# TensorE's order within a head: routing columns, next convolution, low-rank products

## What was changed

In every head but the first, the order of TensorE's instructions changes; no instruction is added or left out.

- Before: first halves (chunks 0 to 3) of ranges 2, 0, 1; second half of range 2; next convolution and input product; two chunks of range 0; turn of `hw`; two chunks of range 0 and two of range 1; lora 2, lora 0; last two chunks of range 1; lora 1. (The last head differs a little.)
- After: first halves of ranges 2, 0; second half of range 2; next convolution and input product; second half of range 0; first half of range 1; turn of `hw`; second half of range 1; lora 2, 0, 1. The wait for bank 1 moves with its first half.

```diff
-                    for s in SEGS:
+                    for s in SEGS[:2]:
                         pe.wait_ge(out_ready[s], i)
                         linear(j, s, range(HALF))
                     pe.wait_ge(y_lo_ready[1], i + 1)
                     linear(j, 2, range(HALF, NC)).then_inc(h_done, 1)
                     next_products()
-                    last = isinstance(i, int) and i == H - 1
-                    linear(j, 0, range(HALF, NC if last else HALF + 2))
-                    if last:
-                        linear(j, 1, range(HALF, HALF + 2))
+                    linear(j, 0, range(HALF, NC))
+                    pe.wait_ge(out_ready[1], i)
+                    linear(j, 1, range(HALF))
                 turn_hw(i, 2 * t + 4 if j == 2 and t is not None else None)
                 if not first:
-                    if not last:
-                        linear(j, 0, range(HALF + 2, NC))
-                        linear(j, 1, range(HALF, HALF + 2))
-                    else:
-                        linear(j, 1, range(HALF + 2, NC))
+                    linear(j, 1, range(HALF, NC))
                 pe.wait_ge(hwt_lo_ready, i + 1)
                 if j == 1 and t is not None:
                     sum_k(t + 1)
-                lora(2)
-                lora(0)
-                if not first and not last:
-                    linear(j, 1, range(HALF + 2, NC))
-                lora(1)
+                for s in SEGS:
+                    lora(s)
```

## The computation

```python
# x: (128 batch, 64 heads, 1024 positions)
u_m = u * mask[:, None, :]
kernel = _get_kernel(log_dt, C, log_A_real, A_imag, Lq)      # (64, 1024)
y = irfft(rfft(u_m, 2*L) * rfft(kernel, 2*L))[..., :Lq]       # causal convolution of each head
y = (y + u_m * D[:, None]) * mask[:, None, :]

base = xf @ W_base.T + b_base                                 # 1024 -> 1024, xf = y
logits = xf @ W_router.T                                      # 8 experts
rw, sel = top_k(logits, 2); rw = softmax(rw)
w = einsum('tk,tke->te', rw, one_hot(sel))
h = einsum('td,erd->ter', xf, A)                              # 8 experts x rank 16
lora = einsum('ter,te,eor->to', h, w, B) * 2.0
out = x + base + lora
```

## Baseline

| | |
|---|---|
| time, median of 3 runs | 1205.85 us (1205.7 to 1206.08) |
| the profiled execution: time, span | 1203.94 us, 1202.2 us |
| TensorE busy | 1179.5 us (98%) |
| VectorE busy | 850.2 us (71%) |
| ScalarE busy | 643.3 us (54%) |
| GpSimd busy | 541.5 us (45%) |
| chain that ended last | PE 95%, of it the linear layer (L1068) 67% |
| longest waits of TensorE | 3.2 us, 3.1 us, 2.8 us, each once |

### Its profile

The page is one execution under the profiler, slowest core; times in us unless marked ns, Lnnn a source line. Parts: engine busy times, 40 slices in busy tenths (PEclk is TensorE's granted clock), DMA queues, the critical chain, the costliest instruction groups (busy, mean ns, idle before and its releaser), DMA issues.

```text
span 1202.2 us, 22983 instructions
## 1 busy us (share of the span) xinstructions
PE 1179.5 (98%) x6553; PEld 1138.6 (95%) x6553; DVE 850.2 (71%) x2454; ACT 643.3 (54%) x1560; POOL 541.5 (45%) x516
## 2 busy tenths in 40 slices
PE   6899999999999999999999999999999999999998
PEld 5789999999999999999999999999999999999998
DVE  7977767676676766767677676766767677676663
ACT  6755556455464554556455474554555455464450
POOL 1264544446364364544446364354534546354331
PEclk8999999999999999999999999999999999999999
DMA  6432332332432332332332432432332332423310
GB/s 251 137 121 84 116 124 73 121 122 69 127 116 74 127 119 71 126 117 73 126 115 76 127 110 81 126 104 86 125 103 88 125 102 90 126 99 92 126 41 35
DMA packets 96839, 128.36 MB, mean 107 GB/s; under 512 B 45616, under 2 KB 70960, under 8 KB 96816
## 3 DMA queue, kind: packets, MB, share of 16 engines
q1 hardware_dynamic: 96672, 127.56, 33.5%
q0 software_dynamic: 144, 0.52, 0.2%
HBM read 81.46 MB, written 33.69 MB: 96 GB/s over the span
## 4 chain that ended last, share of the span: by engine, by line
PE 95%; DVE 3%; ACT 1%; DMA 0%; issue 0%; SPq 0%; DVEq 0%; ACTq 0%
PE ps_base L1068 67%; PE ps_y L1054 7%; PE ps_base L1083 7%; PE ps_u L1044 7%; PE ps_y L1061 7%; DVE w_lo L782 1%; PE ps_h L1078 1%; DVE small L715 0%; DVE state L814 0%; DMA tab<-comb 0%; DVE theta L763 0%; DVE state L806 0%; DMA par<-in_prm_dram 0%; DVE small L707 0%; PE ps_h L1091 0%
## 5 line engine op out<-in xcount | busy, mean ns | idle before, releaser
L1068 PE MATMUL ps_base<-w_hi,y_hi 128*128 128x384 f32 x1512 | 516.7, 342 | 2.8 <-DVE slots L863 2.8
L1068 PE MATMUL ps_base<-w_lo,y_hi 128*128 128x384 f32 x1512 | 511.9, 339 | 0.0
L1068 PE MATMUL ps_base<-w_hi,y_lo 128*128 128x384 f32 x1512 | 511.3, 338 | 0.0
L1068 PEld LDWEIGHTS ps_base<-w_hi,y_hi 128*128 128x128 f32 x1512 | 284.0, 188 | 6.0 <-issue 3.1
L301 POOL TENSOR_TENSOR s_lo<-state,s_hi 128x384 fp32r<-128x384 f32 x126 | 163.6, 1299 | 274.9 <-ACT s_hi L557 272.4
L1068 PEld LDWEIGHTS ps_base<-w_hi,y_lo 128*128 128x128 f32 x1512 | 284.2, 188 | 0.0
L1068 PEld LDWEIGHTS ps_base<-w_lo,y_hi 128*128 128x128 f32 x1512 | 284.0, 188 | 0.0
L307 POOL TENSOR_TENSOR y_lo<-ym,y_hi 128x512 fp32r<-128x512 f32 x63 | 84.9, 1347 | 315.4 <-ACT y_hi L573 315.4
L814 DVE TENSOR_TENSOR state<-state,ps_y 128x128 f32<-128x128 f32 x384 | 110.1, 287 | 130.6 <-ACT ps_y L552 125.1
L551 ACT ACTIVATE ps_y<-state,tab 64x128 f32<-64x128 f32 x384 | 139.6, 364 | 114.3 <-DVE state L814 110.5
L573 ACT ACTIVATE y_hi<-ym 128x512 fp32r<-128x512 f32 x128 | 78.9, 633 | 145.6 <-DVE ym L819 145.6
(11 more groups left out here) (154 smaller groups left out, 1610.2 us busy)
## 6 DMA issues: line engine op xcount, KB each, us to landing
xt_slot<-in_xt_dram SPq DMA_DIRECT2D x64, 512.0 KB, 3.8
slots<-in_x_dram SPq DMA_DIRECT2D x64, 512.0 KB, 3.5
out_dram<-slots SPq DMA_DIRECT2D x63, 512.0 KB, 2.9
toep<-k_dram SPq DMA_DIRECT2D x64, 128.0 KB, 3.1
tab<-comb SPq DMA_DIRECT2D x126, 64.8 KB, 2.9
blocks<-comb SPq DMA_DIRECT2D x488, 8.0 KB, 1.8
w_words<-in_w_all_dram SPq DMA_DIRECT2D x8, 580.0 KB, 9.4
b_words<-in_b_dram SPq DMA_DIRECT2D x1, 512.0 KB, 13.2
```

The lines of the kernel that those rows point to most:

```text
L1068: mm = pe.matmul(ps_base[s][:, 0:SEG[s + 1] - SEG[s]], y[:, j % 2, c, :], w[:, c, SEG[s]:SEG[s + 1]], start=(c == 0 and n == 0), stop=(c = ...
```

## Timing with the edit

Change in run time: +4.0%.

The changed kernel takes 1252.99 us (median of 6 runs, 1252.81 to 1254.43) against 1205.81 us before: ratio 1.0396, 95% interval 1.0384 to 1.0408, so 47 us slower. Its profiled execution took 1254.28 us with a span of 1252.5 us.

The account below looks back on a forecast made before the run. The prediction took TensorE, 98% busy, to bound the kernel. Stalls of 2.4 to 3.0 us per group of four heads, in some 15 groups, made 36 to 45 us, less a little at both ends: 1245 us, within 1226 to 1264.

Parts of the forecast that it names:

- TensorE bounds the kernel, so a new order can only open waits: TensorE, 98% busy, waits for nothing in steady state; the change cannot save work, only open waits; faster had chance 0.04.
- The moves: Next head starts 6 products (1.05 us) sooner after the turn, next convolution 12 (2.1 us) sooner, turn 12 later behind it.
- The turn anchors a serial chain: ScalarE copies hw's turn, and only then, in its order, come the state steps, splits, late states and s_hi.
- What each head would lose: Stalls of TensorE given for each head of a group of four, together 2.4 to 3.0 us.
- for j = 1: GpSimd's tables stand ahead of s_lo, done 13.0 us after the turn, wanted at about 11.9; stall 1.1 to 1.3 us.
- For j = 0: In this head the angle steps stretch the states by 0.8 us; stall about 0.5 us.
- For a plain head: s_hi done 10.1 us after the turn, perhaps 0.2 sooner, wanted at 9.95; stall 0 to 0.2 us.
- For j = 2: The taps' split delays VectorE's first output sum to turn + 4.7 us; TensorE needs its bank at + 3.95; stall 0.7 to 0.9.
- The sum: Group stalls of 2.4 to 3.0 us over some 15 groups: 36 to 45 us, giving 1245 us; slower had chance 0.90.
- The stalls would not be made good: On TensorE each next turn follows the stalls, so their 2.4 to 3.0 us a group stay lost.
- The way to no loss: Routing ends over 1 us sooner, VectorE, ScalarE and GpSimd pull their chain forward equally: 1205.5 us; chance of same 0.06.

## Review

### Why the prediction was right, and where it was short

The main cause, of some 27 of the 47 us: the change shortened the way on TensorE from the turn of `hw` to the next convolution from 13.1 us to 10.0, while the operands of that convolution still come 9.9 to 13.0 us behind the turn. ScalarE begins the states from which they are made only after its copy of the turn. With the convolution alone moved 12 products (2.1 us) later the kernel took 1226.0 us against 1253.0; with the turn alone moved 18 products sooner, 1225.6 us. With TensorE's order left as changed, but ScalarE and VectorE doing the early state steps before they split the turn, it took 1212.4 us.

A second cause, of some 16 us: the low-rank products, now together, let the next head begin 9 products behind the taps' sum instead of 15, and TensorE waits once in four heads for bank 2: VectorE's first output sum, which frees it, stands behind VectorE's split of the taps' sum. Of the 1225.6 us with the turn moved sooner, 15.6 went when the low-rank products were spread as well: 1210.0 us. The last 5 us over the kernel before (1205.1 us beside these runs) stay with the sooner convolution and routing, and no marked wait explains them in full.

The losses of the single heads below are read from the intervals from one turn to the next in the middle of the run, each named by the head whose turn ends it. In the changed kernel they repeat from group to group within 0.05 us, apart from those at both ends of the run.

- **TensorE bounds the kernel, so a new order can only open waits.** Right. It was 98% busy and waited for nothing in the loop; the chain that ended last, 95% TensorE before, is 35% TensorE after. With the turn and the low-rank products back in place and only routing and the convolution sooner, the time was 1210.0 us against 1205.1: the sooner routing bought nothing that shows.
- **The moves.** The next head begins 6 products sooner after the turn and the convolution stands 12 sooner in the head, as forecast. The turn was said to stand 12 products later behind the convolution; by the diff it is 18, and the forecast's later 8.05 us counts 18. Measured in a plain head: 8.13 us (639.85 to 647.98), against 4.89 before.
- **The turn anchors a serial chain, through ScalarE's program order.** Right for the change. s_lo of the head with GpSimd's tables ended 13.02 us after the turn before and 13.04 after; s_hi of a plain head 10.10 before and 9.93 after, sooner by about the 0.2 us forecast. The anchor is order and not data: the reordering of ScalarE and VectorE cut ScalarE's idle time before its copy of the turn from 152.3 us to 14.5, and 40 us came back, some 10 of them at bank 2. By the Trainium skill, PSUM — Partial Sum Buffer, section Engine vs sequencer instructions, the queues of ScalarE, VectorE and GpSimd are strict FIFO (first in, first out). The trace agrees: ScalarE idled 2.34 us before the copy of the turn, from 645.95 us on, while the input product that its next instruction reads had been done since 643.91. The turn isn't the only anchor, though: with it moved 18 products sooner, ScalarE was still splitting y and copied it late, and the operands came 12.2 to 14.8 us behind it.
- **What each head would lose.** Forecast for j = 1 1.1 to 1.3 us, measured 1.32 (19.36 less 18.04). For j = 0 about 0.5, measured 0.59. For a plain head 0 to 0.2, measured 0.11, though its s_hi was in time: the trace shows small delays without a marked wait at the head's start and at the convolution's. For j = 2 0.7 to 0.9, measured 1.08 (19.38 less 18.30). Together 2.4 to 3.0 us a group forecast and 3.10 measured.
- **The sum, 1245 us against 1253.0 measured, inside 1226 to 1264.** The listed stalls add up to 2.3 to 2.9 us a group and not 2.4 to 3.0, so 34.5 to 43.5 us in 15 groups. Against their middle, 2.6, the group lost 0.5 us more, and over half of that is the term of bank 2's wait in head j = 2. There VectorE's first output sum ended at + 4.70 us behind the turn, as forecast; but TensorE was ready at + 3.87 and not 3.95, started at + 4.85, 0.98 us late (1.16 from the product before, where 0.18 is usual), and lost another 0.08 behind it. At s_lo the product started 1.09 us late, within the forecast, and the next one lost another 0.11. These small losses at and behind each wait were put at nothing.
- **The stalls would not be made good.** Right: 3.10 us times 15 groups is 46.5 us of 47.2. TensorE had no slack in which to catch up, and every next turn stood behind the stall.
- **The way to no loss, the whole chain pulled forward by the sooner routing.** It did not happen, and the changed kernel's trace shows the reason. VectorE did finish `hw` sooner, 3.4 to 4.4 us ahead of the turn instead of 2.1, but ScalarE waits for the turn in front of the states, so this only made its wait longer (152.3 us in all against 34.6).
- **One thing that I had not seen:** the taps' sum hangs on the place of the low-rank products. With them alone spread again, the sum came 6 products nearer to the turn, VectorE's 0.80 us of waiting for it vanished, and the kernel took 1239.8 us, 13 us less than the changed one; counting only the later use of the bank, I had expected 5.

### What to carry to other kernels

Where one engine is full and the others have slack, cost a new order by the distances on the full engine between what starts a chain and what uses its end, and compare them with the chain's length in the trace; here 10.0 and about 12 us stood against chains of 10.1 and 13.0 in the trace before. Read the chain's length again when its start is moved: moved sooner, it can hang on something else (it grew by 1.8 to 2.3 us here). Look at the idle time of an engine that isn't the bottleneck for what stands behind it in its program order: work there that needs nothing of the awaited result is tied to it all the same. The idle time itself is no measure of the loss: with 115.8 us of it and with 4.4 the kernel took the same 1226 us. If a full engine must be reordered, move the producer's independent work ahead of the wait first; that alone made the same TensorE order 40 us cheaper, though not faster than the kernel before.

### What the runs showed of the hardware

A product that had waited for its operands delayed TensorE by more than the wait in the profile: 1.20 us for a marked 0.93, 1.06 for a marked 0.82. In both, 0.16 us is a matter of counting: the mark starts at the end of the product before, and a next one otherwise starts 0.16 us ahead of that end (durations 0.39 and 0.34, distances 0.23 and 0.18). The other 0.11 and 0.08 are the second product's later start. With no wait marked, a convolution of the changed kernel whose s_hi had ended 0.12 us before (620.96 + 0.63, start at 621.71) still had its second product 0.28 us behind the first instead of 0.23.

In the changed kernel routing on VectorE ran into GpSimd's s_lo of the same moment (602.81 to 604.12). VectorE's timeline:

```profile
602.78 0.21 DVE L834 TENSOR_TENSOR before<-logit 128x64 f32<-128x64 f32 x1
603.03 1.17 DVE L836 TENSOR_TENSOR before<-before,lower 128x64 f32<-128x64 f32 x1
```

L836 took 1.17 us here, ending at 604.20, just behind GpSimd's instruction; so it did in 15 of its 64 executions, and 0.22 to 0.23 in the others. By the Trainium skill, SBUF — State Buffer, section Summary: rules for kernel authors, when VectorE has two SBUF inputs and the GpSimd instruction reads SBUF, the one that is issued second blocks until the first is done. This row agrees: L836 started 0.22 us after s_lo. It cost nothing here, since `hw` was still done 4.4 us before the turn (606.09 against 610.45).
